# A whole quad of heads as one loop body, the switch of keys and values in four parts, and feed-forward steps at other places

## What was changed

Loops: PE, DVE and SP run a whole quad as the loop's body, in five kinds (`BODIES`); the last quad is written out. ACT's loop has four quads as its body. Switch: `a_cur` and `v_cur` are copied in four parts of eight tiles, each when the last unit has used its part, and PE waits for each part apart. Feed-forward: in quads 4 to 11 items move to later steps in three of four pairs, and staging to steps 49 and 51; in quads 12 to 14 an item set stands within one unit, six units in the first of these quads and five in the others; in the last quad units 1 to 7 have one set of four tiles each, which needs the context of the unit before stored and loaded again. Of the tokens, `ffn` takes two tiles in 48 pairs (44 before), `ffn4` seven sets (eight before), `stage_ffn_last` four tiles (eight before). First convolution: after the first five samples POOL's gathers wait for counts of DVE's own steps; the first and the last round are written out. SP: the loads of the next quad's queries come earlier in a pair, the stores of ctx later. The core of the diff:

```diff
+    ROUND_STEPS = 2 * W + FINISH_STEPS
+    S2 = ROUND_STEPS - 3
+    THIRD = [S2 + k // 3 for k in range(TAPS)]
+    NEXT_FIRST = [S2 + 3 + k // 3 for k in range(TAPS)]
+    FINISHING = [ROUND_STEPS + 3 + (FINISH_STEPS - 2) * k // (2 * TAPS) for k in range(2 * TAPS)]
...
+        def gather(i, j, at=None, ticks=(0,) * TAPS):
+            for k in range(TAPS):
+                if k == 0:
+                    pool.wait_ge(idx_ready, i * W + j + 1)
+                if at is not None and (k == 0 or ticks[k] > ticks[k - 1]):
+                    pool.wait_ge(dv, at + ticks[k])
...
+        def later(i, last=False):
+            at = (i - 2) * ROUND_STEPS + 2 * W
+            gather(i, 1, at, THIRD)
+            gather(i, 2, at, NEXT_FIRST)
+            gather(i, 3, at, FINISHING[:TAPS])
+            if not last:
+                gather(i + 1, 0, at, FINISHING[TAPS:])
+        for j in range(W):
+            gather(0, j)
+        gather(1, 0)
+        with pool.Fori(1, ROUNDS - 1) as i:
+            later(i)
+        later(ROUNDS - 1, True)
...
-    def switch_dve(self, dve, qd):
-        v = self.nc.vector
-        if not isinstance(qd, int) or qd > 0:
-            dve.wait_ge(self.sc_ready, qd * (QPAIRS * self.STEPS))
-        v.tensor_copy(self.a[:], self.a_next[:]).then_inc(self.a_switched, 1)
-        dve.wait_ge(self.pv_done, qd * (UNITS * self.UNIT) + self.PV_START)
-        v.tensor_copy(self.v[:], self.v_next[:]).then_inc(self.v_switched, 1)
...
+    def switch_a_dve(self, dve, qd, part, first=False):
+        if not first:
+            used = (UNITS - 1) * self.UNIT_STEPS + self.last_slab(part) // self.WIDE + 1
+            dve.wait_ge(self.sc_ready, (qd - 1) * self.QUAD_STEPS + used)
+        cols = slice(part * self.PART * P, (part + 1) * self.PART * P)
+        self.nc.vector.tensor_copy(self.a[:, cols], self.a_next[:, cols]).then_inc(self.a_switched, 1)
...
-    def pair_pe(self, pe, n, background, a_next_need):
+    def quad_pe(self, pe, qd, background, follows):
...
-        for k in range(self.SC, self.STEPS + self.SC):
-            if k == self.UNIT_STEPS:
...
+        for k in range(self.SC, self.QUAD_STEPS + self.SC):
+            u, j = divmod(k, self.UNIT_STEPS)
+            pe.wait_ge(self.exp_done, qd * self.QUAD_STEPS + (k + 1))
+            if u < UNITS or follows:
+                if j == 0:
+                    pe.wait_ge(self.units_ready, qd * UNITS + (u + 1))
+                part = self.slabs(j)[-1] // (4 * self.PART)
+                if u == UNITS and j == 0:
+                    pe.wait_ge(self.a_switched, qd * self.PARTS + (self.PARTS + 1))
+                elif u == 0 and part > self.slabs(j - 1)[-1] // (4 * self.PART):
+                    pe.wait_ge(self.a_switched, qd * self.PARTS + (part + 1))
+                self.scores(pe, k)
+            ready = sum(self.exp_for(g) <= k - self.SC for g in range(UNITS * self.UNIT))
+            at_once = UNITS * self.UNIT if u == UNITS else 0 if k in background else 1
...
+    FFN4_FIRST = 2 * PAIRS // 4 - UNITS
...
+    BODIES = ((0, LAG // QPAIRS, "conv", ()), (LAG // QPAIRS, CONV_END, "conv ffn", (0, 2, 4, 6)),
+              (CONV_END, CONV_END + 1, "ffn", (0, 1, 2, 4, 5, 6)), (CONV_END + 1, QUADRUPLES - 1, "ffn", (0, 2, 3, 4, 6)),
+              (QUADRUPLES - 1, QUADRUPLES, "last", ()))
...
+        def last_quad(qd):
+            sp.wait_ge(conv.stored, (PAIRS - LEAD) * 48)
+            for s in range(2):
+                sp.wait_ge(conv.gathered[s], (PAIRS - LEAD + 1 - s) * (16 * TAPS))
+            for u in range(1, UNITS):
+                m = FFN4_FIRST + u - 1
+                at.store_ctx(sp, qd, u - 1)
+                if u > 1:
+                    ffn4.store_sp(sp, m - 1)
+                at.wait_ctx(sp, qd, u - 1)
+                sp.sem_inc(ctx_there, 1)
+                ffn4.load_sp(sp, m)
...
-        with act.Fori(0, PAIRS // 4) as i:
+        with act.Fori(0, QUADRUPLES // 4) as i:
...
+                if final:
+                    switch(qd, 0)
+                if with_ffn:
+                    ffn.first_dve(dve, m)
+                if final:
+                    switch(qd, 1)
+                    at.stage_dve(dve, qd + 1, p)
+                if with_ffn:
+                    ffn.second_dve(dve, m)
+            switch(qd, 2)
+            at.staged_dve(dve, qd + 1, p)
+            if with_ffn:
+                ffn.last_dve(dve, m)
+            switch(qd, 3)
...
+                if u in with_ffn:
+                    m = m0 + with_ffn.index(u)
+                    ffn.norm_dve(dve, m)
+                    ffn.turned_dve(dve)
+                    ffn.first_dve(dve, m)
+                    ffn.second_dve(dve, m)
+                    ffn.last_dve(dve, m)
+                if final:
+                    switch(qd, 1)
+                if u % 2:
+                    at.stage_dve(dve, qd + 1, u // 2)
+                    at.staged_dve(dve, qd + 1, u // 2)
...
+            for u in range(UNITS):
+                m = FFN4_FIRST + u - 1
+                read(qd, u)
+                if u > 1:
+                    ffn4.last_dve(dve, m - 1)
+                finish(qd, u)
+                if u:
+                    ffn4.norm_dve(dve, m)
+                    ffn4.turned_dve(dve)
+                    ffn4.first_dve(dve, m)
+                    ffn4.second_dve(dve, m)
...
+        def conv_items(qd, with_ffn, m0):
...
+                for i, k in enumerate((49, 53, 70, 72, 74, 76, 77) if final else (53, 56, 72, 74, 76, 78, 79)):
+                    if with_ffn:
+                        bg[k0 + k] = lambda m=m, i=i: ffn.item_pe(pe, m, i)
+                for i, k in enumerate((80, 82) if final else (49, 51)):
+                    bg[k0 + k] = lambda p=p, i=i: at.stage_pe(pe, qd + 1, p, i)
...
+                if u in with_ffn:
+                    m = m0 + with_ffn.index(u)
+                    for i, k in enumerate((9, 12, 21, 23, 25, 27, 28)):
+                        bg[k0 + k] = lambda m=m, i=i: ffn.item_pe(pe, m, i)
+                if u % 2:
+                    for i, k in enumerate((37, 39)):
+                        bg[k0 + k] = lambda u=u, i=i: at.stage_pe(pe, qd + 1, u // 2, i)
...
+                if u:
+                    for i, k in enumerate((11, 14, 26, 28, 30, 32, 34, 36, 37, 38, 40)):
+                        bg[k0 + k] = lambda m=m, i=i: ffn4.item_pe(pe, m, i)
...
             with pe.Fori(q0, q1) as qd:
-                with pe.Fori(0, QPAIRS) as p:
...
-                    if has_ffn and follows:
-                        for i, k in enumerate((49, 53, 70, 72, 74, 76, 77) if has_conv else (53, 57, 66, 68, 70, 72, 74)):
...
-                        m = (LAST - LAG) // 2 + 2 * (n - LAST)
-                        for i, k in enumerate((10, 16, 27, 29, 31, 33, 35, 37, 38, 39, 41)):
-                            bg[k] = lambda i=i: ffn4.item_pe(pe, m, i)
-                        for i, k in enumerate((53, 59, 70, 72, 74, 76, 78, 80, 81, 82, 84)):
-                            bg[k] = lambda i=i: ffn4.item_pe(pe, m + 1, i)
...
-                        bg[80] = lambda: at.stage_pe(pe, qd + 1, p, 0)
-                        bg[82] = lambda: at.stage_pe(pe, qd + 1, p, 1)
...
-    W = 8
-    FIRST = (2 * (PAIRS - QPAIRS - LAG) + 8 * QPAIRS) // W
-    ROUNDS = 2 * PAIRS // W - FIRST
+    W = 4
+    FIRST = 2 * PAIRS // W - 1
+    ROUNDS = 1
```

More of the change, by code:

```diff
@@ L1077, in _ @@
+        for q0, q1, kind, with_ffn, _, _, ffn0 in SEGMENTS:
+            if kind == "last":
+                last_quad(q0)
+                continue
+            with sp.Fori(q0, q1) as qd:
+                m0 = (qd - q0) * len(with_ffn) + ffn0
+                if "conv" in kind:
+                    conv_quad(qd, with_ffn, m0)
+                else:
+                    ffn_quad(qd, with_ffn, m0)
         for s in range(2):
@@ L1117, in _ @@
         at.unit_dve(0, 0)
-        at.switch_dve(dve, 0)
+        for part in range(at.PARTS):
+            at.switch_a_dve(dve, 0, part, first=True)
+        for part in range(at.PARTS - 1):
+            at.first_v_dve(part)
         st = Steps(dve, conv.dv)
@@ new lines, in last_quad @@
+        def last_quad(qd):
+            for s in range(2):
+                dve.wait_ge(conv.gathered[s], (PAIRS - LEAD + 1 - s) * (16 * TAPS))
+            ffn4.init_dve(dve)
+            for u in range(UNITS):
+                m = FFN4_FIRST + u - 1
+                read(qd, u)
+                if u > 1:
+                    ffn4.last_dve(dve, m - 1)
+                finish(qd, u)
+                if u:
[3 more added lines that the diff above has]
+                    ffn4.second_dve(dve, m)
@@ new lines, in _ @@
+        for q0, q1, kind, with_ffn, misc0, per, ffn0 in SEGMENTS:
+            if kind == "last":
+                misc.start(misc0)
+                last_quad(q0)
+                assert misc.d == per
+                continue
+            with dve.Fori(q0, q1) as qd:
+                misc.start((qd - q0) * per + misc0)
```

(26 more changed lines are left out.)

339 lines of the change are left out of this document (166 added, 173 removed).

## The computation

```python
# layer 0: deformable convolution, 9 taps a pixel, 4 gathered corners a tap
value = (hh * hw * v1 + hh * lw * v2 + lh * hw * v3 + lh * lw * v4) * mask[..., None]
x = x + jnp.einsum('nhwkc,ock->nohw', value, dcn_w.reshape(out_c, in_c, kk))
# layer 1: attention (16 heads of 8, q = k = v), then a feed-forward step
qkv = _qz_ring(heads + rx_theta)            # products of cosines
attn = jax.nn.softmax(jnp.einsum('bhsd,bhtd->bhst', q, q) / np.sqrt(D), axis=-1)
ctx = jnp.einsum('bhst,bhtd->bhsd', attn, q)
x1 = _ln(x + ctx @ w_comb.T + b_comb, g1, beta1)
zf = jnp.cos(x1[..., :NQ_FFN]) * jnp.cos(ry_theta)
ffn_out = jax.nn.relu(zf @ w1.T + b1) @ w2.T + b2
t = t + _ln(x1 + ffn_out, g2, beta2)
# then a mixture of experts over the tokens
```

## Where the time went without the edit

| what | before |
|---|---|
| median of 3 runs | 9405.38 us (9402.66 to 9411.91) |
| profiled execution: time / span | 9394.81 us / 9393.0 us |
| mean granted clock of PE | 0.913 |
| PE matmuls busy | 7766.6 us, 83% of the span |
| PE weight loads busy | 2198.8 us, 23% |
| ACT busy | 7718.2 us, 82% |
| DVE busy | 3736.9 us, 40% |
| POOL busy | 1117.1 us, 12% |

### Profiler output for the unedited kernel

One profiled execution on the slowest core, in us unless ns is written; L12 is line 12 of the kernel. 1 busy time (PEld: TensorE's weight loads), 2 busy tenths in 40 slices (PEclk: granted clock), 3 DMA queues, 4 the chain that ended last, 5 costly groups with the idle time before them and its releaser, 6 DMA issues. The chain is left out here.

```text
span 9393.0 us, 174491 instructions
## 1 busy us (share of the span) xinstructions
PE 7766.6 (83%) x59313; PEld 2198.8 (23%) x59313; DVE 3736.9 (40%) x14147; ACT 7718.2 (82%) x6216; POOL 1117.1 (12%) x1165
## 2 busy tenths in 40 slices
PE   4344888888889999999989899999988888888648
PEld 1343222222222222222222222222211111122224
DVE  3455433333334444444454444544422222133431
ACT  1121899999999999999999999999999999987441
POOL 0443111111111111111111111111000000000000
PEclk7666999999999999999999999999999999998775
DMA  6443111111111111111111111111100000000115
GB/s 214 142 127 101 53 46 47 45 46 46 47 46 49 49 45 49 51 49 50 50 48 49 47 50 48 50 47 50 27 7 7 6 7 6 7 15 13 28 57 179
DMA packets 514904, 493.60 MB, mean 53 GB/s; under 512 B 227913, under 2 KB 417033, under 8 KB 513426
## 3 DMA queue, kind: packets, MB, share of 16 engines
q0 software_dynamic: 92880, 304.42, 11.0%
q1 hardware_dynamic: 421058, 176.26, 7.1%
HBM read 398.77 MB, written 81.79 MB: 51 GB/s over the span
## 5 line engine op out<-in xcount | busy, mean ns | idle before, releaser
L870 ACT ACTIVATE e<-sc 128x1536 f32<-128x1536 f32 x5376 | 7305.6, 1620 | 388.3 <-PE sc L806 382.3
L825 PE MATMUL acc<-e,v_cur 128*9 128x512 f32 x32256 | 4449.3, 614 | 84.2 <-DVE acc_sb L761 82.2
L806 PE MATMUL sc<-b_unit,a_cur 32*128 32x512 f16 x16390 | 2226.5, 393 | 726.0 <-ACT e L870 614.8
L806 PEld LDWEIGHTS sc<-b_unit,a_cur 32*128 32x128 f16 x16390 | 544.2, 91 | 4684.2 <-ACT e L870 4201.2
L531 POOL DMA_INDIRECT corners<-table,idx_st x873 | 841.6, 964 | 4992.6 <-ACT e L870 4863.1
L825 PEld LDWEIGHTS acc<-e,v_cur 128*9 128x9 f32 x32256 | 494.5, 89 | 1128.7 <-issue 1100.9
L555 DVE SCALAR_TENSOR_TENSOR val<-corners,w_st,val 128x128 f32<-128x128 f32 x2619 | 711.4, 345 | 7.8 <-DVE ctx_t L774 7.6
L761 DVE COPY acc_sb<-acc 128x512 f32<-128x512 f32 x129 | 89.2, 691 | 1106.3 <-PE acc L825 1012.3
L453 ACT COPY cf_val_t<-cf_ps_t 128x512 f32<-128x512 f32 (+1 forms) x96 | 44.4, 478 | 495.6 <-remote 296.7
L478 PE MATMUL cf_ps_t<-ident,cf_val 128*128 128x128 f32 x1152 | 181.4, 312 | 277.9 <-issue 195.6
L569 DVE COPY val_t<-misc 128x512 f32<-128x512 f32 (+1 forms) x288 | 160.8, 558 | 518.1 <-PE misc L602 518.1
(11 more groups left out here) (325 smaller groups left out, 4945.0 us busy)
## 6 DMA issues: line engine op xcount, KB each, us to landing
table<-pix SPq DMA_DIRECT2D x16, 2304.0 KB, 18.4
ew<-in_ew SPq DMA_DIRECT2D x16, 1024.0 KB, 5.3
ew<-in_ew SPq DMA_DIRECT2D x64, 256.0 KB, 6.2
corners<-table,idx_st POOLq DMA_INDIRECT x873
x_ch<-in_x SPq DMA_DIRECT2D x4, 2048.0 KB, 10.5
qn<-q SPq DMA_DIRECT2D x64, 128.0 KB
ctx<-ctx_t SPq DMA_DIRECT2D x128, 64.0 KB, 1.8
out<-y SPq DMA_DIRECT2D x32, 256.0 KB, 2.0
```

The costliest lines, as they stand in the source:

```text
L806: last = self.nc.tensor.matmul(self.sc[k % self.SC][:, i, :], self.a[rows, t * P:(t + 1) * P], self.bst[s][rows, :], start=True, stop=True)
L825: last = self.nc.tensor.matmul(self.acc[32 * h:32 * h + self.E1, :], self.v[:, t, h, :], self.e_of(j)[:, i, :], start=(t == 0), stop=(t == ...
L870: self.nc.scalar.activation(self.e_of(j)[:], self.sc[k % self.SC][:, 0:width, :], ACT.Exp, scale=1.0 / HD ** 0.5).then_inc(self.exp_done, 1)
```

## Timing with the edit

The edit saved 4.8% of the run time.

The changed kernel takes **8950.92 us** (median of 8 runs, 8912.32 to 8957.72) against 9402.05 us of the kernel before in the same comparison: a ratio of 0.9521 with a 95% interval of 0.9503 to 0.954. Forecast were 8,990 us in a range of 8,870 to 9,120. The profiled execution of the change took 8958.73 us (span 8956.9), 436 less than that of before; the forecast had 416 less.

The account below looks back on a forecast made before the run. ScalarE's exponentials, 57.31 us a unit, were taken as the main stage's floor; terms of -53, -155, -57, -35, -31 and -85 sum to -416 from 9394.8 us, giving 8,979, forecast as 8,990 with the median's offset; range 8,870 to 9,120.

Parts of the forecast that it names:

- Loops: Main stage: branches back fall from 60 to 11; each that stays costs 4.4 us, bounds 2.99 and 6.0.
- Convolution and feed-forward quads: Next eight quads: 90 us above the floor instead of 245, -155; two of seven lower-clock units kept.
- Feed-forward quads: Next three quads: 16 bursts at 1.0 plus one loop end 4.4, 20 us instead of 77, -57.
- The switch: Middle quads' ends: first scores need only a quarter of a_cur, copied some 20 us earlier; the 4.20 us wait goes.
- Last quad: Last quad: seven items instead of eight, 11.6 us above the floor for six units; 87 us instead of 122, -35.
- Gathers: First convolution: gathers released by VectorE's ticks, rounds of 68 instead of 79.8 us, 14 at the start; -85.
- The first: Rival, first convolution: gathers still run one behind the other and TensorE is held as before; 9,075 us, chance 0.20.
- The second: Rival, first convolution: TensorE passes its place between releases, rounds of 54; 8,895 us, chance 0.12.
- The third: Rival, middle quads: VectorE's chain from ctx to zf too long, each of 48 bursts waits; 9,450 us, chance 0.05.
- The fourth: Rival: last quad's gains gone and 3 to 4 us more at each of 15 quad ends; 9,090 us, chance 0.08.

Follow-up runs that it names:

- e6: The changed kernel with all 16 quads written out for TensorE, VectorE and SyncE, no branch back left in the main stage: 8883.92 us, ratio 0.9453.
- e5: The changed kernel with 64 semaphore-counting instructions more on TensorE's queue ahead of the first convolution's loop: 8882.83 us, ratio 0.945.
- e1: The changed kernel with the old gathers, issued without waits in one loop of eight rounds: 9049.12 us, ratio 0.9625.
- e3: The changed kernel with all four part copies of a_cur and v_cur behind the quad's last feed-forward step: 8946.26 us, ratio 0.9517.
- e9: The changed kernel with the second sample's gathers released two a VectorE tick instead of three, the third's one tick later: 8908.65 us, ratio 0.9483.
- e2: The changed kernel with feed-forward items and staging of all pairs of quads 4 to 11 at the old steps: 8949.98 us, ratio 0.9517.
- e7: The changed kernel with the eleven items of a last-quad unit at later steps (14 to 42 instead of 11 to 40): 8939.53 us, ratio 0.9503.

## Review

### Why the prediction held, and where its steps failed

**Loops.** The step was right in kind: 60 branches back became 11, and e6 shows that in convolution quads nothing else stood behind them. Its size, 4.4 us for every branch that stays, was right only where the clock falls: convolution quads lose 1.6 to 2.1 (59.41 - 57.31) where the granted clock stays at 1.00 behind the branch, as in the change's profile, and 3.8 to 4.8 in other runs where it falls to 0.94. In the middle quads I had 4.4 for TensorE and 1.6 for VectorE's loop end, 6.0; it measured 6.7 (64.49 - 57.76, e6). That these are near is luck: 5 of them go with e5, which leaves VectorE's loop as it is, and belong to a second stall of TensorE of 2.6 to 2.9 us and the lower clock behind it. No row of before could show it, since the loop's head stood elsewhere in the code.

**Convolution and feed-forward quads** missed most, by 34 us. The step that failed is "in the last pair it stays, so I keep two of the seven": all eight last units fell in the profiled run, 8 x 5.6 = 45 instead of 11. The place was right as far as no long fall came at step 72; to carry the count of one run over to another was wrong, as e1 and e3 to e9 with 1 to 7 show. One of the signs that I had named for being wrong did show here: the lower clock in units without a branch. What moving the other pairs' steps saves is small too: e2 gives back 9 to 12 us.

**Feed-forward quads.** The sum (20 forecast, 16.8 measured) is near because two misses cancel: the three first units are 10.3 us above the floor together, where one loop end at 4.4 was put, and units with a burst take 57.8 to 57.9, some 0.5 above it instead of 1.0.

**The switch.** I put the wait for a_cur (4.2 us) into the gain; e3 prices the part copies at 1.3 us a quad end. The branch's stall at the same place would have hidden most of the copy.

**Last quad.** 11.6 us a unit were forecast, 8.3 came in the unit shown (65.60 - 57.31) and 8.6 on the mean of six: PE waits 3.93 us for ctx (shown under e7) where I had 5, with the lower clock behind the wait counted in, and 2 more. The two long falls did not come; instead each of the seven units runs a short stretch at the lower clock (share 0.95 to 0.97). The order (store, load, wait) was the one foreseen.

**Gathers.** Forecast were rounds of 68, measured 66.7 on average; the start gave 24 us instead of 14. The reason, TensorE held until the released gathers are through, is borne out by e1 and e9. Wrong in it was that TensorE stands at one place of its code ("passes its place"): e5 moved the code and the hold stayed with the gathers. The round without a hold was added up wrongly: 48.6 + 7 are 55.6, not 54, so e9's best round of 57.4 is nearer to it than it looks.

**Rivals.** The first (the gates give nothing) is refuted by e1. The second (they give all, rounds of 54) did not come with the change; e9 comes near it in its best round (57.4), not in the others (60.4 to 64.8). The third (late zf) did not come: a chain of 23.8 us, a margin of 1.7 where 1.4 was forecast. The fourth holds in part: quad ends do wait on, at a stall that moves with the place of the code; the last quad's gain came.

**The sum.** That 435 us came where 416 were forecast is in part luck: the middle quads gave 34 less, the last quad 31 and the first convolution 17 more, and these cancel.

### What to carry to other kernels

Price a loop's end at its own place: the stall of TensorE, what it covers (a copy, a table load), and whether a second one stands a few instructions behind the loop's head; 64 idle instructions ahead were worth some 30 us here. Before a wait beside such a stall is paid for with an edit, ask whether it would be seen at all: four part copies bought 1.3 us a quad end. Gathers in a long row belong where TensorE waits anyway; elsewhere pauses between fours kept it running. Look then at the other engines too: in e9 ScalarE stood still beside the row of gathers that was left.

### What the runs showed of the hardware that was not expected

- A gather in flight does not slow TensorE by itself. It ran on for 8.6 us (503.41 to 511.99) in the change and 11.3 us (544.45 to 555.77) in the earlier trace rows while gathers followed one another, then issued matmuls one by one until 2 to 4 us behind the last gather's issue. In e9 ScalarE stood still for 16.47 and 15.78 us in the same way. What they wait for then is not named by any record; that it is code is not shown.
- A shift of the code by 64 instructions took some 5 us from each of seven loop heads (36 us together).
- The long stretch at the lower clock level came in the same code in 1 to 8 of 8 places; those places had two pauses of TensorE in a row (0.95 and 0.64 us in the unit shown). Where only one stood (step 72) it never came, and a brief one in 16 of 312 units.
